# Request order of expert weights, early turning of rows, and double weight chunks in heads 48 to 55

**Profiler page.** The page is one execution under the profiler, slowest core; times in us unless marked ns, Lnnn a source line. Parts: engine busy times, 40 slices in busy tenths (PEclk is TensorE's granted clock), DMA queues, the critical chain, the costliest instruction groups (busy, mean ns, idle before and its releaser), DMA issues. The chain is left out here.

```text
span 1365.2 us, 22715 instructions
## 1 busy us (share of the span) xinstructions
PE 1320.7 (97%) x6836; PEld 1100.7 (81%) x6836; DVE 851.9 (62%) x1753; ACT 687.3 (50%) x1615; POOL 383.4 (28%) x353
## 2 busy tenths in 40 slices
PE   6899999999999999999999999998999999999997
PEld 3668777888888888888888888886787888878886
DVE  5788745666666666666766666666676443434567
ACT  3334427666666666666776666664312232322232
POOL 0335465000012091030650302800032323232153
PEclk9999999999999999999999999999999999999999
DMA  9999989967677669696799875793746888887375
GB/s 290 388 343 373 372 299 313 338 229 233 203 279 271 234 233 329 206 337 206 250 371 370 275 236 195 266 372 130 279 162 238 307 316 320 318 321 269 125 236 171
DMA packets 160057, 375.57 MB, mean 275 GB/s; under 512 B 23164, under 2 KB 80576, under 8 KB 147696
## 3 DMA queue, kind: packets, MB, share of 16 engines
q1 hardware_dynamic: 144416, 314.32, 65.5%
q0 software_dynamic: 15568, 60.32, 12.5%
HBM read 245.84 MB, written 128.22 MB: 274 GB/s over the span
## 5 line engine op out<-in xcount | busy, mean ns | idle before, releaser
L1194 ACT ACTIVATE a_pr<-a_pr,a_stat 128x128 f32<-128x128 f32 (+3 forms) x256 | 142.0, 555 | 72.3 <-DVE a_stat L1273 72.3
L1200 ACT ACTIVATE a_pr<-a_pr,a_stat 128x128 f32<-128x128 f32 (+3 forms) x256 | 122.3, 550 | 0.5 <-DVE a_stat L1278 0.5
L1400 PE MATMUL a_psY<-a_pT,a_cv 128*128 128x512 f32 x564 | 118.1, 353 | 0.3 <-issue 0.3
L1400 PEld LDWEIGHTS a_psY<-a_pT,a_cv 128*128 128x128 f32 x564 | 101.3, 188 | 20.8 <-issue 0.7
L1273 DVE CUSTOM_DVE_ANT_0 a_pr<-a_psS,f_mask 128x256 f32<-128x256 f32 (+2 forms) x192 | 101.0, 555 | 23.0 <-PE a_psS L1388 22.4
L1213 ACT ACTIVATE a_pT<-a_psT 128x512 fp32r<-128x512 f32 x128 | 69.4, 597 | 74.3 <-PE a_psT L1416 74.3
L102 PE MATMUL a_psX<-a_hT,a_wqk 128*128 128x512 f32 (+1 forms) x256 | 100.0, 391 | 1.2 <-DVEq L1260 1.0
L103 PE MATMUL a_psX<-a_hT,a_wqk 128*128 128x512 f32 (+1 forms) x256 | 99.7, 390 | 0.0
L104 PE MATMUL a_psX<-a_hT,a_wqk 128*128 128x512 f32 (+1 forms) x256 | 99.6, 389 | 0.0
L1289 DVE SCALAR_TENSOR_TENSOR a_qT<-a_psX,a_qT 128x512 fp32r<-128x512 f32 x64 | 44.2, 691 | 83.8 <-ACT a_qT L1204 83.8
L1301 DVE TENSOR_TENSOR a_pT<-a_psT,a_pT 128x512 fp32r<-128x512 f32 x128 | 82.0, 682 | 11.8 <-ACT a_pT L1213 11.8
(11 more groups left out here) (386 smaller groups left out, 3645.5 us busy)
## 6 DMA issues: line engine op xcount, KB each, us to landing
w1s_d<-a_ws SPq DMA_DIRECT2D x72, 512.0 KB, 3.5
a_wqk<-wqk_d SPq DMA_DIRECT2D x64, 512.0 KB, 4.6
a_mh<-mhl_d SPq DMA_DIRECT2D x32, 1024.0 KB, 5.5
s_ring<-w1s_d SPq DMA_DIRECT2D x16, 2048.0 KB, 9.3
w2s_d<-a_ws SPq DMA_DIRECT2D x72, 256.0 KB, 4.1
qpe_d<-p_qs SPq DMA_DIRECT2D x16, 1024.0 KB, 5.0
a_rw<-in_L_ffn_rw SPq DMA_DIRECT2D x128, 128.0 KB, 3.6
a_qpe<-qpe_d SPq DMA_DIRECT2D x64, 256.0 KB, 2.7
```

The source lines that it names most:

```text
L1194: nc.scalar.activation(pr[i], pr[i], ACT.Exp, bias=nmax[:, i:i + 1], scale=-1.0, accum_out=rsum[:, i:i + 1]).then_inc(ex, 1)
L1200: nc.scalar.activation(pr[i], pr[i], ACT.Copy, scale=rinv[:, i:i + 1]).then_inc(nr, 1)
L1400: last = nc.tensor.matmul(two_of(bank)[:, :, (2 - k) * P:2 * P], cv[:, j, cs], pT[:, :, ps, o:o + k * P], start=m == 0, stop=m == len(part ...
```

**Timings so far.**

| quantity | value |
| --- | --- |
| median of 3 runs | 1366.5 us (1364.1 to 1367.63) |
| profiled execution, its own time | 1367.06 us |
| its span | 1365.2 us |
| PE busy | 1320.7 us (97%) |
| DVE busy | 851.9 us (62%) |
| ACT busy | 687.3 us (50%) |
| POOL busy | 383.4 us (28%) |
| DMA, mean over the span | 275 GB/s |
| mean granted clock of PE | 0.997 of full speed |

**Reference program.**

```python
h = _layernorm(x) * (1 + ca) + sa
x = x + ga * attention(h)          # 4 batches x 16 heads, causal
h = _layernorm(x) * (1 + cb) + sb
y = gelu(h @ g[e] + gb[e]) * (h @ w1[e] + b1[e])
out_e = y @ w2[e] + b2[e]          # every expert e; the top 2 of 16 are combined
x = x + gb * (h + shared + routed)
```

**Change tried.** There are three parts.

In stage two, SP asks for the first weight of the next expert before it waits for the last expert's weights to land and announces them. Before, both waits stood ahead of the next request.

Between the stages, one of two barriers goes. The PSUM banks of the first norm's rows are allocated once for both stages, and the 16 transposes of batch 0's rows are made in stage one, half of them ahead of PE's last output product and half behind it. The last of four multiplications by the gate moves from DVE's end of stage one into stage two, and three small loads of SP and what follows them wait for it.

In stage one, the double chunks move from heads 40 to 47 to heads 48 to 55, together with the second norm's statistics of batch 2; the loop behind them, and some others of few passes, are unrolled.

```diff
     def free_sems(self):
-        self.nc.all_engine_barrier()
         self.nc.clear_and_free_semaphores(self.sems)
         self.nc.all_engine_barrier()
...
-        psX = K.ps("a_psX", [P, 512], F32, ctx)
-        psY = K.ps("a_psY", [P, 512], F32, ctx)
-        psT = K.ps("a_psT", [P, 2, 512], F32, ctx)
+        psX, psY, psT = K.banks[:, 0, 0], K.banks[:, 0, 1], K.banks[:, 1]
...
-        DBL = (10, 12)
+        DBL = (12, 14)
         EARLY = DBL[0] * 4
...
-                with eng.Fori(DBL[1], B * QB - 1) as m:
+                for m in range(DBL[1], B * QB - 1):
                     two(m, 2)
...
-                for m in range(*DBL):
-                    two(m, 1)
-                two(3 * QB, 2)
-                two(3 * QB + 1, 2, 2)
-                with eng.Fori(3 * QB + 2, B * QB - 1) as m:
+                with eng.Fori(2 * QB + 2, DBL[0]) as m:
+                    two(m, 0)
+                assert DBL == (3 * QB, 3 * QB + 2)
+                two(DBL[0], 1)
+                two(DBL[0] + 1, 1, 2)
+                for m in range(DBL[1], B * QB - 1):
                     two(m, 2)
...
-                    if n == B * PAIRS - 1:
+                    if n == B * PAIRS - 1 and t < TB - 1:
                         dve.wait_ge(ac, n * 4 + t + 1 + TB)
                         N.last_share(dve, t)
...
+                def first_turned(c):
+                    for t in range(TB):
+                        m = nc.tensor.transpose(turned_bank[:, c, t * P:(t + 1) * P], N.h[:, t, c * P:(c + 1) * P], K.ident[:, :])
+                    m.then_inc(first_t, 1)
...
                 for i, (n, t) in enumerate(rest):
+                    if i == len(rest) - 1:
+                        pe.wait_ge(K.rows_in, 16)
+                        first_turned(0)
+                        first_turned(1)
                     output(n, n % 2, t, ends[i % 2], 1)
...
+                first_turned(2)
+                first_turned(3)
...
+                sp.wait_ge(share_ok, 1)
                 sp.dma_start(small, K.ins["c_small"].broadcast_to([P, NS])).then_inc(c_in, 16)
...
-                def expert(e, i, s):
+                def announce(s, n):
+                    sp.wait_ge(rw1_in[s], n * 16)
+                    sp.sem_inc(landed1, 1)
+                    sp.wait_ge(rw2_in[s], n * 16)
+                    sp.sem_inc(landed2, 1)
+
+                def expert(e, s, landing=None):
                     done = sp.value_load(lead[0:1, bass.ds(e - 2, 1)], min_val=1, max_val=NBLK)
                     sp.wait_ge(fo, done)
                     sp.sem_inc(step_p, 1)
                     sp.dma_start(ring1[:, s]...).then_inc(rw1_in[s], 16)
+                    if landing is not None:
+                        announce(*landing)
                     sp.wait_ge(oo, done)
                     sp.dma_start(ring2[:, s]...).then_inc(rw2_in[s], 16)
-                    sp.wait_ge(rw1_in[s], i * 16)
-                    sp.sem_inc(landed1, 1)
-                    sp.wait_ge(rw2_in[s], i * 16)
-                    sp.sem_inc(landed2, 1)
...
+                N.last_share(dve, TB - 1).then_inc(share_ok, 1)
+                dve.wait_ge(share_ok, 1)
                 N.last_sums(dve, acc_free)
...
-                pe.wait_ge(K.rows_in, 16)
-                for c in range(DC):
-                    x_trans(0, c)
+                pe.sem_inc(x_t, DC)
```

More of the change, by code:

```diff
@@ L261, in stage_front @@
         wst = qs[:, :, :, :].bitcast(F32).rearrange("p a b n -> p (a b n)").rearrange("p (c n) -> p c n", c=DC)
-        px = K.ps("p_px", [P, 2, S], F32, ctx)
-        pc = K.ps("p_pc", [P, 2, S], F32, ctx)
+        px, pc = K.banks[:, 0], K.banks[:, 1]
         pq = K.ps("p_pq", [P, 2, 2, S], F32, ctx)
@@ L866, in last_share @@
             dve.wait_ge(self.loaded, 16 * SH + 32 * B)
-        self.K.nc.vector.tensor_tensor(self.acc[:, i], self.acc[:, i], self.rows[:, 0], ALU.mult)
+        return self.K.nc.vector.tensor_tensor(self.acc[:, i], self.acc[:, i], self.rows[:, 0], ALU.mult)
     def last_sums(self, dve, freed):
@@ L980, in stage_attention @@
         spare_bank = [psY[0:B, :], psZ[0:B, :]]
+        first_t = K.sem("a_first_t")
+        turned_bank = K.banks.rearrange("p a b n -> p (a b) n")
         N.sems("a_")
@@ L1112, in _ @@
                     four(m, 4, 1)
-                with sp.Fori(DBL[1], B * H // 4 - 1) as m:
+                for m in range(DBL[1], B * H // 4 - 1):
                     four(m, 4, 2)
@@ L1557, in stage_ffn @@
         place_of = {0: 0, 1: 1, LAST: 2, 2: 3}
-        pg = K.ps("s_pg", [P, 2, 2, S], F32, ctx)
+        pg = K.banks
         po = K.ps("s_po", [P, 2, D], F32, ctx)
@@ L1572, in stage_ffn @@
         h3_ok, acc_free, base3 = sem("h3_ok"), sem("acc_free"), sem("base3")
+        share_ok = sem("share_ok")
         bias_t, bias_ok, wa_hi, wa_ok = sem("bias_t"), sem("bias_ok"), sem("wa_hi"), sem("wa_ok")
@@ L1703, in expert @@
                                  K.w2s_d[bass.ds(e, 1)].rearrange("a p f s n -> (a p) (f s n)")).then_inc(rw2_in[s], 16)
-                    sp.wait_ge(rw1_in[s], i * 16)
-                    sp.sem_inc(landed1, 1)
-                    sp.wait_ge(rw2_in[s], i * 16)
-                    sp.sem_inc(landed2, 1)
+                assert E % RS == 1
+                expert(RS, 0)
                 with sp.Fori(1, E // RS) as i:
[L1710 to L1713, removed]
+                    for s in range(1, RS + 1):
+                        expert(i * RS + s, s % RS, (s - 1, i))
+                announce(0, E // RS)
                 sp.wait_ge(oo, sp.value_load(lead[0:1, E - 2:E - 1], min_val=1, max_val=NBLK))
@@ L2471, in program @@
             hT = K.sb("a_hT", [P, 2, DC, 2, S], F32R, K_N)
+            K.banks = K.ps("x_banks", [P, 2, 2, S], F32, K_N)[:, :, :, :]
             K.rows_in, K.shared_in = nc.alloc_semaphore(name="x_rows_in"), nc.alloc_semaphore(name="x_shared_in")
```

**Estimate beforehand.** The prediction took PE to bound the kernel in nearly every stretch; gains of 2.8 + 3.2 + 0.5 = 6.5 us left 1360.0 us, range 1355.0 to 1365.0.

**Effect.** The kernel now needs 0.53% less time.

Over 15 runs each, the kernel after took 1360.06 us (median; 1358.02 to 1363.46) and the kernel before 1368.27 us (1364.1 to 1372.93). The ratio is 0.9947 with a 95% interval of 0.9937 to 0.9957: 7.25 us faster (0.0053 x 1368.27), between 5.9 and 8.6. The two medians themselves lie 8.2 us apart, inside that range. The kernel before had a median of 1366.5 us in the three runs known ahead of the prediction, so the forecast is best compared by its gain of 6.5 us; that its 1360.0 us meets the measured time to 0.1 us is chance. The profiled execution after took 1362.64 us, with a span of 1360.8 us, 4.4 us less than the span before.

What follows compares the result with a forecast made beforehand.

Steps and rivals of the forecast that it cites:

- first term: Stage one, double chunks moved to heads 48 to 55: 2.8 of 3.6 us of PE's waits on a_qT given back.
- term for expert weights: Stage two: a first weight asked for earlier lands before PE needs it; 3.2 of PE's 3.4 us wait gained.
- term for the barriers: Between the stages: PE's 3.3 us wait shrinks by one barrier, transposes moved, not removed; 0.5 us gained.
- strongest way to end slower: Doubled heads stall on batch 3's loads, second weight delayed, stage two's start 1 us longer: about 1371 us; slower by over 0.3%: 0.08.

**Why the prediction was right in its sum and wrong in one term.**

The forecast was 6.5 us of gain in three terms; 7.25 us were measured (5.9 to 8.6). That the sum came so near is partly luck: by the middle values of each part measured alone, its first term was 1.9 us too small and the other two 1.6 and 1.5 us too large.

The main cause is the move of the double chunks from heads 40 to 47 to heads 48 to 55: done alone it gains 4.7 us (ratio 0.9966, 0.9949 to 0.9983), more than half of the whole. The reason given was right: raw weight chunks landed late beside POOL's transfers for the norm, which fell into the doubled heads, and PE waited for the query behind ACT and DVE. Both had to meet. With 3 MB of that traffic held back and the doubles left in place, the raw chunks of 690 to 725 us landed in 4.5 us where they took 7.7, and PE's 3.6 us of waits there went, though POOL's arithmetic stayed. With the doubles moved and POOL's traffic left, chunks still took 8.8 us around there (8.2 before, both over 700 to 725 us), and PE had no wait, since a head then had only one to split. The kernel with the traffic held back was not faster (ratio 1.0003), because its delayed loads made a new wait of 5.0 us further on; the mechanism rests on the traces. The loops unrolled together with the move were not timed apart from it. The size was too small: the term was 2.8 us, read from the one execution profiled, whose doubled heads lost 3.6 us. Two other executions with the doubles at their old place lost 6.3 and 3.3 us, while four with them moved lost nothing there. This wait had no fixed length, and the forecast took it from one trace.

The term for expert weights (3.2 us) has the right mechanism and a reading error. The request that PE waited for was named as that of 1232.99 us; in the trace PE's wait ends at 1228.33 us, before that request, so it hung on the one of 1219.26 us. The argument carries over: the request stood behind SP's waits for landings, and with the new order it goes out at 1201.20 us, 18 us sooner. PE waited 3.4, 3.8, 2.9 and 3.4 us for such an announcement in the four profiled executions with the old order, and not at all in the four with the new one. In time, the new order alone gave 1.6 us (0.9988, 0.9973 to 1.0003), and added to the moved doubles some 4 us (0.9966 to 0.9937); both are in accord with about 3 us, but neither is sharp, so this gain rests on the wait that went.

The term for the barriers (0.5 us of gain) is the step that failed. It held that PE's wait of 3.3 us at the two barriers would shrink by one of them, with the moved transposes counted against that. Alone, this part measured 1.0007 (0.9992 to 1.0021): no gain shown, and its price is open between 1.1 us of gain and 2.9 us of loss. What the traces show is this. Of the 3.3 us, PE spent 1.45 us (942.80 to 944.25) on DVE's last sums and multiplication, and only 1.85 us on the barriers and the freeing between them. The barrier left out is worth 0.3 us of that: from the end of the last work to SP's first request it takes 1.83 to 1.85 us in the five kernels with two barriers and 1.55 us in the three with one. The multiplication moved behind the barrier is worth another 0.7 us. The 16 early transposes take this 1.0 us back: from SP's last store to that request it is 15.9 to 16.0 us before and after the change, and 14.95 us only in the kernel that leaves the barrier out and moves the multiplication but keeps the transposes in stage two. And what they take out of stage two was not on its path: the next rows are asked for only behind the barrier, and PE, done with its first products, waited 2.8 us for them. The forecast had named that limit, but not that PE would then work at half clock, 0.50 from 949.5 to 955.5 us, on products; in the kernel before, the clock read 0.50 from 946.7 to 949.5 us, mostly during the transposes. In the profiled execution of the whole change, the start of stage two (from SP's first request to its store of the last rows) took 29.8 us, against 26.9 us before and 26.5 us with the transposes left there. With the barriers' part alone it took 27.4 us, and in the five kernels without it 26.4 to 27.7 us, so how much is lost in the median is not settled.

The strongest way to end slower that the forecast named did not come. It had the moved doubles stall on the loads of batch 3; in the kernel after, raw chunks landed there in a median of about 4 us at a DMA share of 0.95 (755 to 845 us), and PE did not wait. It also had a first weight asked for ahead delay a second weight that PE needs sooner; PE had no such wait.

**What to carry to other kernels.**

Where the time of two bursts of transfers is free, set them apart: 3 to 6 us of waits vanished by moving one burst by eight heads, with no byte less. Before pricing a barrier by the wait that stands there, see how much of the wait is another engine's last work: here one of two barriers was worth 0.3 us of a wait of 3.3. Work moved ahead of a barrier helps only if what follows it does not wait for something that is asked for behind the barrier; look first at which transfer the next stage's second step needs. Where a wait hangs on traffic, read its length from several executions before putting a number on it.

**What the runs showed of the hardware that was not expected.**

A full DMA share does not by itself hold a kernel up. With POOL's traffic held back, the share in the doubled heads stayed at 0.98 to 1.00 and PE had no gap; beside that traffic it read 1.04, and chunks took 7.7 instead of 4.5 us. Nor did slow landing by itself: with one chunk to a head, chunks took 8.8 us (700 to 725 us), and PE had no gap.

Waits of 3.2 and 2.8 us of PE, with 3 us of matmuls between them, were followed by a granted clock of 0.50, the lower of its two levels (1.2 GHz). Windows of the whole change:

```profile
943.50:946.70 3.20, 3.15 (x14) 2.37 (x14) 3.17 (x7) 0.85 (x3) 0.00 (x0) 1.00 0.63 220
946.70:949.50 2.80, 0.07 (x2) 0.00 (x0) 1.93 (x4) 0.00 (x0) 0.00 (x0) 0.85 0.93 336
949.50:951.10 1.60, 1.55 (x8) 1.56 (x9) 0.00 (x0) 0.40 (x1) 0.00 (x0) 0.50 1.20 480
951.10:955.50 4.40, 4.40 (x12) 3.51 (x12) 3.77 (x6) 2.76 (x4) 0.00 (x0) 0.50 0.97 414
```

The clock was still 1.00 right after the first wait and fell in the second, so here it was the work behind the second wait that paid. With the barriers' part alone, a first wait of the same 3.2 us at the same place was followed at once by 0.50 (947.86 to 952.00 us); why it went one way there and the other way here stays open. In the kernel before, the one wait of 3.3 us was followed at once by 0.59 (946.13 to 949.00 us). With the transposes left in stage two, waits of 2.3 and 1.2 us left it at 1.00. The Trainium skill states in "Advanced Engine Details and Errata", section "Clock Domains", that PE's array is gated to 1.2 GHz when idle; the trace agrees, with 0.50.
